# Residual base by a TensorE product in all three attentions, copied out by ScalarE

## The edit

The product of the identity with the base XB starts the accumulation that the projection ends, so the bank holds the residual sum. ScalarE copies it out beside the other parts, from a third column block of `flipped`, which has three buffers now; VectorE takes its statistics from that copy. GpSimd adds the epsilon for the first five batches, and it does the multiplication of `late_query`. The first attention issues its scores ahead of the flips as the others do, while `slots` still deals its banks in the order of before, the flips first; ScalarE makes all four exponentials of a batch in a row.

```diff
@@ -161,8 +160,8 @@
     def wait_flip_read(self, pe, i):
 
         pe.wait_ge(self.flipped_copied, i + 2)
-        if i >= 3:
-            pe.wait_ge(self.residual_ready, i - 2)
+        if self.late and 1 <= i <= HB:
+            pe.wait_ge(self.late, i)
 
     def wait_bank(self, pe, what, i, g=0):
 
...
@@ -281,7 +280,7 @@
     PT = att[:].rearrange("p (i g j t) -> p i g j t", i=2, g=G, j=J)
     PTk = att[:, 0:6 * G * T].rearrange("p (i g j t) -> p i g j t", i=2, g=G, j=3)
     mxp = sb("mxp", [128, 3, G, 32]); negsel = sb("negsel", [128, J, T], BF16); selc = sb("selc", [128, J])
-    flipped = sb("flipped", [128, 2, 2 * T])
+    flipped = sb("flipped", [128, 3, 3 * T])
     outT = sb("outT", [128, 2, T]); rs = sb("rs", [128, 2, H]); oN = sb("oN", [128, 2, D])
     R = sb("R", [128, B, D]); st = sb("st", [128, B, 6]); mv = sb("mv", [128, B, 2]); ve = sb("ve", [128, B]); rstd = sb("rstd", [128, B])
     ve4 = sb("ve4", [128, B]); rstd4 = sb("rstd4", [128, B])
...
@@ -540,7 +539,9 @@
         def attention_pool(at, later=None):
 
             for b in range(B):
-                pool.wait_ge(at.eps_ready, b + 1)
+                pool.wait_ge(at.var_ready, b + 1)
+                if b < EPS_BY_POOL:
+                    step(P_.tensor_scalar(out=ve[:, b:b + 1], in0=mv[:, b, 1:2], scalar1=EPS, scalar2=None, op0=ALU.add))
                 P_.tensor_tensor(out=rstd[:, b:b + 1], in0=ve[:, b:b + 1], in1=neg_half[:, 0:1], op=ALU.pow)\
                     .then_inc(at.rstd_ready, 1)
                 if later:
...
@@ -602,6 +603,11 @@
         for b in range(HB, B):
             n = slice(b * H, (b + 1) * H)
             P_.tensor_tensor(out=hr1[:, n], in0=hvar[:, n], in1=half_bh[:, 0:H], op=ALU.pow).then_inc(event("q_rstd"), 1)
+            pool.wait_ge(event("q_rstd"), b - HB + 1)
+            aring.wait_copied(pool, "q2.1")
+            q = qc[:, b, :].rearrange("p (h d) -> p h d", d=HD)
+            P_.tensor_tensor(out=q, in0=q, in1=hr1[:, n].rearrange("p (h o) -> p h o", o=1).to_broadcast([128, H, HD]), op=ALU.mult)\
+                .then_inc(event("q_normed"), 1)
         quarters = iter(range(4))
 
         def value_quarter():
...
@@ -697,7 +703,7 @@
 
             for i in range(-1, B + 4):
                 if 0 <= i < B:
-                    exponentials(i, range(G) if at.packed and i + 2 < B else (0, 1))
+                    exponentials(i, range(G) if i + 2 < B else (0, 1))
                 if 0 <= i - 1 < B:
 
                     act.wait_ge(at.pv_done, i)
...
@@ -998,29 +1006,22 @@
                              rstds[0:rows].rearrange("p (n o) -> p n o", o=1).to_broadcast([rows, B * H, HD]),
                              ALU.mult).then_inc(event(done), 1)
 
+        def residual(r):
+            return flipped[:, r % 3, 2 * T:3 * T]
+
         def statistics(at, r):
-            dve.wait_ge(at.residual_ready, r + 1)
-            step(V_.bn_stats(st[:, r, :], R[:, r, :]))
-            step(V_.bn_aggr(mv[:, r, :], st[:, r, :]))
-            V_.tensor_scalar(ve[:, r:r + 1], mv[:, r, 1:2], EPS, None, ALU.add).then_inc(at.eps_ready, 1)
+            dve.wait_ge(at.flipped_copied, r + 5)
+            step(V_.bn_stats(st[:, r, :], residual(r)))
+            ins = V_.bn_aggr(mv[:, r, :], st[:, r, :])
+            if r >= EPS_BY_POOL:
+                step(ins)
+                ins = V_.tensor_scalar(ve[:, r:r + 1], mv[:, r, 1:2], EPS, None, ALU.add)
+            ins.then_inc(at.var_ready, 1)
 
         def apply(at, b):
             dve.wait_ge(at.rstd_ready, b + 1)
-            V_.tensor_scalar(at.Xout[:, b, :], R[:, b, :], mv[:, b, 0:1], rstd[:, b:b + 1],
+            V_.tensor_scalar(at.Xout[:, b, :], residual(b), mv[:, b, 0:1], rstd[:, b:b + 1],
                              ALU.subtract, ALU.mult).then_inc(at.x_ready, 1)
-
-        def residual(at, r):
-
-            i = r + 3
-            dve.wait_ge(at.proj_ready, r + 1)
-            if i < B + 2:
-                dve.wait_ge(at.flipped_copied, i + 2)
-            if at.late and i <= HB:
-                dve.wait_ge(at.late, i)
-            if r == 0 and not at.masked:
-                dve.wait_ge(at.xb_ready, 2 if at.late else 1)
-            V_.tensor_tensor(R[:, r, :], at.XB[:, r, :], PS[:, at.bank("flip", i), 2 * T:3 * T], ALU.add)\
-                .then_inc(at.residual_ready, 1)
 
         def out_heads(at, n):
             return PS[:, at.out_bank(n), 0:2 * T].rearrange("p (u w) -> p u w", u=H // 2)[:, :, 0:2 * (HD + 1)]\
...
@@ -1051,8 +1052,6 @@
 
             for i in range(B, B + 4):
                 r, b, n = i - 3, i - 4, i - 1
-                if r < B:
-                    residual(at, r)
                 if n < B:
                     normalise(at, n, inverse(at, n))
                 if r < B:
...
@@ -1082,16 +1081,11 @@
             for i in range(-2, B):
                 ahead, done, added, left = i + 2 < B, 0 <= i - 1, 0 <= i - 3, 0 <= i - 4 < B - 5
                 b, n, r = i - 4, i - 1, i - 3
-                if added and not at.packed:
-                    residual(at, r)
                 if ahead:
                     maximum(i + 2, 0)
-                    if at.packed:
-                        maximum(i + 2, 1)
+                    maximum(i + 2, 1)
                 if done:
                     inverted = inverse(at, n)
-                if ahead and not at.packed:
-                    maximum(i + 2, 1)
                 if done:
                     normalise(at, n, inverted)
                 if i in middle:
...
@@ -1100,8 +1094,6 @@
                     maximum(i + 2, 2)
                     maximum(i + 2, 3)
                     remainder(i + 2, 0)
-                if added and at.packed:
-                    residual(at, r)
                 if left:
                     apply(at, b)
                 if ahead:
...
@@ -1205,31 +1197,20 @@
                              t.rearrange("p (n o) -> p n o", o=1).to_broadcast([128, HB * H, HD]),
                              ALU.mult).then_inc(dring.copied, 1)
 
-        def late_query(b):
-
-            dve.wait_ge(event("q_rstd"), b - HB + 1)
-            aring.wait_copied(dve, "q2.1")
-            q = qc[:, b, :].rearrange("p (h d) -> p h d", d=HD)
-            V_.tensor_tensor(q, q, hr1[:, b * H:(b + 1) * H].rearrange("p (h o) -> p h o", o=1).to_broadcast([128, H, HD]),
-                             ALU.mult).then_inc(event("q_normed"), 1)
-
         def first_half_between(at):
 
-            residual(at, 5)
             statistics(at, 5)
+            normalise(at, 7, inverse(at, 7))
             query_variances(0)
             apply(at, 4)
-            normalise(at, 7, inverse(at, 7))
             first_queries()
-            residual(at, 6)
             statistics(at, 6)
-            residual(at, 7)
             statistics(at, 7)
             apply(at, 5)
             apply(at, 6)
 
         attention_vector(at1, {-1: weights2, 0: key_variances, 1: weights5, 5: keys_normed}, ending=first_half_between)
-        attention_vector(at2, {-1: lambda: query_variances(1), **{b - HB: lambda b=b: late_query(b) for b in range(HB, B)}},
+        attention_vector(at2, {-1: lambda: query_variances(1)},
                          {-2: lambda: apply(at1, B - 1)})
 
 
...
@@ -1641,9 +1622,11 @@
                 bank = at.bank("flip", i)
                 if 0 <= i - 3 < B:
                     r = i - 3
+                    if r % HB == 0 and not at.masked:
+                        pe.wait_ge(at.xb_ready, r // HB + 1 if at.late else 1)
+                    M_(PS[:, bank, 2 * T:3 * T], ident[:], at.XB[:, r, :], start=True, stop=False)
                     pe.wait_ge(at.flipped_copied, r + 4)
-                    M_(PS[:, bank, 2 * T:3 * T], flipped[:, (r + 2) % 2, T:2 * T], at.Wo, start=True, stop=True)\
-                        .then_inc(at.proj_ready, 1)
+                    ins = M_(PS[:, bank, 2 * T:3 * T], flipped[:, (r + 2) % 3, T:2 * T], at.Wo, start=False, stop=True)
                 if at.late and 1 <= i <= HB:
                     pe.wait_ge(event("q_normed"), i)
                     nc.tensor.transpose(PS[:, bank, 3 * T:4 * T], qc[:, HB + i - 1, :], ident[:])
...
@@ -1653,8 +1636,7 @@
                 if 0 <= i - 2 < B:
                     pe.wait_ge(at.normed, i - 1)
                     ins = nc.tensor.transpose(PS[:, bank, T:2 * T], oN[:, (i - 2) % 2, :], ident[:])
-                if i < B + 2:
-                    ins.then_inc(at.flipped_ready, 1)
+                ins.then_inc(at.flipped_ready, 1)
 
             scores(0)
             opening[1]()
...
@@ -1669,7 +1651,7 @@
                     opening[4]()
                 if 0 <= i - 1 < B:
                     weigh(i - 1)
-                if at.packed and i + 2 < B:
+                if i + 2 < B:
                     scores(i + 2)
                 if i < B + 3:
                     flips(i)
...
@@ -1677,8 +1659,6 @@
 
                     pe.wait_ge(at.exp_ready, G * min(i, B))
                     middle[i]()
```

(26 more changed lines are left out.)

## What the kernel has to compute

```python
x = _layernorm(x + _L0_attn_ref(x, ...), axis=-1)          # first attention: 128 keys
x = _layernorm(x + _L0_xattn_ref(x, ctx_1024, ...), axis=-1)   # second: 77 keys
...
x = _layernorm(x + _L1_xattn_ref(x, ctx_1024, ctx_1024, mask, ...), axis=-1)   # third: 77 keys, masked

def _L0_attn_ref(x, ...):
    ...
    attn = softmax(einsum('bhqd,bhkd->bhqk', q, k) / sqrt(8))
    out = einsum('bhqk,bhkd->bhqd', attn, v)
    out = out @ w_out + b_out
    return residual + out
```

## Baseline

| what | before |
|---|---|
| median of 3 runs | 391.08 us (389.5 to 392.7) |
| the profiled execution | 389.95 us, span 388.1 us |
| TensorE busy | 354.7 us, 91% |
| VectorE, ScalarE, GpSimd busy | 277.1, 210.6, 145.3 us |
| chain that ended last | TensorE 77%, VectorE 12%, ScalarE 5% |
| TensorE busy in 39 to 45 us (first attention) | 5.51 of 6 us |
| TensorE busy in 92 to 98 us (second) | 5.84 of 6 us |
| TensorE busy in 272 to 278 us (third) | 5.83 of 6 us |

### Profiler output for the unedited kernel

The page is one execution under the profiler, slowest core; times in us unless marked ns, Lnnn a source line. Parts: engine busy times, 40 slices in busy tenths (PEclk is TensorE's granted clock), DMA queues, the critical chain, the costliest instruction groups (busy, mean ns, idle before and its releaser), DMA issues.

```text
span 388.1 us, 9573 instructions
## 1 busy us (share of the span) xinstructions
PE 354.7 (91%) x3793; PEld 237.8 (61%) x3793; DVE 277.1 (71%) x711; ACT 210.6 (54%) x427; POOL 145.3 (37%) x127
## 2 busy tenths in 40 slices
PE   4988888799989899989999998999998999999991
PEld 2655666467748465657777767466764566666671
DVE  6898787769758978887999977755765445454446
ACT  2855568775762629899999930144454521222210
POOL 5948972483451600077899951100111000000002
PEclk9999999999999999999999999999999999999997
DMA  6436100000000030412233420810000000000001
GB/s 171 90 73 32 10 3 1 4 2 3 3 2 0 3 18 2 128 41 90 82 117 104 106 12 3 279 49 3 2 5 2 0 0 0 2 1 0 2 0 54
DMA packets 36520, 14.52 MB, mean 37 GB/s; under 512 B 26164, under 2 KB 33773, under 8 KB 36477
## 3 DMA queue, kind: packets, MB, share of 16 engines
q1 hardware_dynamic: 35178, 13.21, 14.7%
q10 hardware_dynamic: 1299, 0.71, 0.6%
HBM read 12.63 MB, written 0.57 MB: 34 GB/s over the span
## 4 chain that ended last, share of the span: by engine, by line
PE 77%; DVE 12%; ACT 5%; issue 3%; POOL 1%; DMA 1%; POOLq 0%; DVEq 0%
PE PS L2058 10%; PE PS L2157 7%; PE PS L2161 7%; PE PS L2188 7%; PE PS L1634 6%; PE PS L1607 5%; PE PS L2045 5%; PE PS L1583 5%; DVE mxp L1069 4%; PE PS L1540 4%; PE PS L1850 2%; PE PS L1535 2%; PE PS L1546 2%; PE PS L1602 2%; PE PS L1645 2%
## 5 line engine op out<-in xcount | busy, mean ns | idle before, releaser
L695 ACT ACTIVATE att<-PS 103x384 f32<-103x384 f32 (+1 forms) x96 | 43.9, 527 | 33.2 <-PE PS L1613 33.2
L1069 DVE TENSOR_REDUCE mxp<-PS 128x4 f32<-128x308 f32 (+1 forms) x96 | 47.6, 539 | 19.8 <-PE PS L1583 19.6
L934 ACT ACTIVATE kM<-PS 128x512 f32<-128x512 f32 x32 | 19.1, 597 | 55.4 <-PE PS L2157 55.4
L538 POOL TENSOR_TENSOR rstd<-ve,neg_half 128x4 f32<-128x4 f32 x6 | 6.2, 1026 | 104.3 <-DVE ve L964 104.3
L1479 DVE TENSOR_TENSOR big<-kM,PS 128x512 f32<-128x512 f32 x32 | 21.9, 688 | 27.3 <-PE PS L2161 26.0
L1395 DVE TENSOR_TENSOR_SCAN big<-big,PS 128x768 f32<-128x768 f32 x22 | 38.2, 1746 | 2.5 <-PE PS L2045 2.2
L544 POOL TENSOR_TENSOR rstd<-ve,neg_half 128x1 f32<-128x1 f32 x24 | 14.3, 594 | 67.8 <-DVE ve L1005 67.8
L2157 PE MATMUL PS<-xT,V 128*128 128x512 f32 x64 | 33.0, 596 | 1.2 <-DVE xT L1467 0.8
L2161 PE MATMUL PS<-xT,V 128*128 128x512 f32 x64 | 32.7, 592 | 0.0
L2188 PEld LDWEIGHTS PS<-big 128*128 128x128 f32 x256 | 29.7, 192 | 3.3 <-issue 3.3
L2188 PE MATMUL PS<-big 128*128 128x128 f32 x256 | 29.7, 275 | 0.0
(11 more groups left out here) (361 smaller groups left out, 812.4 us busy)
## 6 DMA issues: line engine op xcount, KB each, us to landing
kM<-Cdram SPq DMA_DIRECT2D x6, 384.0 KB, 3.5
XH<-Cdram SPq DMA_DIRECT2D x5, 384.0 KB, 3.5
xT<-Cdram SPq DMA_DIRECT2D x5, 384.0 KB, 3.9
V<-in_L_ffn_Wg SPq DMA_DIRECT2D x1, 1024.0 KB, 5.9
V<-in_L_ffn_Wu SPq DMA_DIRECT2D x1, 1024.0 KB, 8.5
out_x<-X SPq DMA_DIRECT2D x2, 256.0 KB, 2.3
ctxN<-in_ctx ACTq DMA_DIRECT2D x1, 308.0 KB
X<-in_x SPq DMA_DIRECT2D x1, 256.0 KB, 3.6
```

The source lines that it names most:

```text
L695: A_((PTk if at.packed else PT)[0:at.kt, i % 2, g], bank4(at.bank("exp", i, g), at.kt)[:, 0:nt, :], ACT.Exp, scale=at.scale).then_inc(at.e ...
L1069: V_.tensor_reduce(mxp[:, b % 3, g, 0:J], PS[:, at.bank("max", b, g), 0:J * nk].rearrange("p (j k) -> p j k", j=J), axis=AX.X, op=ALU.max) ...
```

## Expected

TensorE was taken to set the pace where the change acts. Second attention 2.9, third 2.3 and first 2, less 1.5 us for VectorE's tails, made +5.7 us, rounded down to +5: 396 us, between 392 and 400.

## Measured

Slower: a run takes 0.72% more time than it did.

The changed kernel takes 393.88 us (median of 16 runs, 392.33 to 395.61) against 390.91 us for the kernel before in the same runs. The ratio is 1.0072, with a 95% interval of 1.0054 to 1.0090: slower by 2.8 us by the ratio and 3.0 us by the medians. The profiled execution took 395.03 us, so it is one of the slower ones, and the profile of before (389.95 us) one of the faster; the spans of the two profiles are therefore 5.0 us apart.

A forecast was written before the change was run, and what follows sets the result against it.

The forecast's parts named there:

- The likeliest case, +5 us: Whole kernel: the sum of +5.7 us, rounded down to +5 since gaps may swallow products; slower by over 1% had chance 0.73.
- a product of this shape takes 0.42 us: All three attentions: price of each added product of identity and residual base; 24 add some 10 us of TensorE work.
- TensorE without a gap: Second attention: chain has no gap, so five batches pay full price, 2.1 us, plus about 0.8 us in its tail.
- the mechanism in the first attention: First attention: scores ahead hide the maximum, but shifted scores wait for ScalarE's copy; about 0.5 us more per base batch, 2 us.
- VectorE's shorter tails: Ends of the attentions: VectorE, relieved of the residual add and most epsilons, gives back some 1.5 us.
- Third attention: Third attention: five batches at about 0.3 us, 1.5 us, and 0.8 us in the tail; 2.3 us in the sum.
- The way to the other side: Base product runs in existing gaps; hidden maximum gives the first attention 0.6 us for each of eight batches; about 388 us.

## Review

### Why the prediction was right in its direction and range, and wrong in its prices

**The main cause, as shown.** The loss comes from 24 new products of the identity with the residual base on TensorE, the engine that sets the pace in all three attentions. With the product left out of the changed kernel the time was that of the kernel before (ratio 0.9998, against 1.0072 with it), and with the product alone added to the kernel before the ratio was 1.0101. Two kernels that have the flips ahead of the scores in the first attention, as before, and everything else of the change, give the same price: 1.0049 with the product, 0.9976 without, 0.73% or 2.9 us. In the profiles that pair differs by 0.64 us up to the end of the first attention, 0.92 in the second and 0.67 in the third.

**The balance.** Product +2.9 us; the new order of the first attention +0.9 us (1.0072 against 1.0049 with the product, 0.9998 against 0.9976 without; the intervals overlap, but the step shows it, 5.47 us against 5.19); the rest, with the residual add off VectorE, -0.9 us (0.9976, interval to 1.0001). The sum is the measured +2.9 us. This split depends on the order in which the parts are taken: starting from the product alone (1.0101, 1.0069 to 1.0132), the product costs 3.9 us and the rest gives 2.0 us back (1.0049, 1.0016 to 1.0082); the intervals of these two ratios overlap.

**Forecast: 396 us, 392 to 400, slower. Measured: 393.88 us.** Direction and range held. The likeliest case, +5 us, was nearly twice the measured +2.8 us, and the 0.73 given to a loss of over 1% was too much, as the whole interval (0.54% to 0.90%) lies under 1%. That the two profiles lie 5.0 us apart is luck: 1.04 us of it is in a stretch that the change doesn't touch.

**Mis-sized: "a product of this shape takes 0.42 us".** One product is a pair of matmul instructions in the profile, and the 0.42 us was read from the first pair of full-width ones after the scores. In the changed kernel the new pair takes that 0.42 us and the projection behind it only 0.22 us, so the price of one more is 0.22 us. TensorE's busy time rose by 5.0 us (354.7 to 359.7) and not by 10. The pieces of the chain are cut at modelled ends; from start to start the two pairs take 0.32 and 0.23 us (273.60, 273.92 and 274.15 us in the timeline of the changed kernel), so a part of the 0.42 us was never a time that a further product could cost. The Trainium skill, in "TensorE: Matmul & The Clock Gate", section "Step-by-step: what each phase is for", says that one product drains while the next streams in, so that products back to back cost less than one by itself. The trace agrees in so far as a pair behind a pair takes 0.22 us; but the first pair is not by itself either, it follows the scores without idle time, so no run here shows that the drain is what it pays for.

**Wrong: the second attention as "TensorE without a gap".** In the chain of before that held from 84.23 us to 94.83 us, and not for the rest: waits for a maximum of 0.48 us with a handover of 0.14 us stand at 79.76, 83.62 and 95.21 us. The forecast also had five products between the first and the last shifted scores where there are four. The last of the three waits took in a whole product. Before:

```profile
95.21 0.48 DVE mxp L1069
95.69 0.14 issue
95.83 0.92 PE PS L1607 x24
```

and after, with the product ahead and no wait:

```profile
96.16 0.42 PE PS L1627 x2
...
97.23 0.87 PE PS L1588 x24
```

The four steps with a product took 4.01, 3.95, 3.83 and 3.13 us instead of 3.86, 3.88, 3.86 and 3.04. So even in the stretch without a wait a product cost 0.15 and 0.07 us and not 0.22: before, the shifted scores stood behind 0.06 and 0.03 us without work and took 0.92 us, and behind the product they follow at once and take 0.85 us. From the first to the last shifted scores the stage grew from 25.82 us (73.05 to 98.87) to 26.11 us (74.25 to 100.36), 0.29 us where 2.1 was forecast. Its tail, in whose chain no wait for VectorE stands, grew from 8.38 to 9.18 us: four products at about 0.2 us, 0.80 us in all. That is the forecast number, though by luck: with five of eight products counted ahead of the tail, the forecast left three for it, at more than 0.22 us each.

**Right: the mechanism in the first attention.** The forecast said that scores ahead of the flips hide the maximum, but that the shifted scores then wait for ScalarE's copy, since the bank of the flips is dealt first, and that scores wait for the second exponentials. Both waits stand in the chain. Three steps with a base took 5.46, 5.47 and 5.47 us instead of 4.98, 4.97 and 4.98, the 0.5 us that was forecast; the two steps before them, without a base, took 4.68 and 4.86 instead of 4.65 and 4.90. The parts, which the forecast did not give, were 0.22 us of product and 0.27 us of order. From the second shifted scores to the last the stage grew by 1.59 us (from 27.77 us, 26.62 to 54.39, to 29.36 us, 26.55 to 55.91), where 2 was forecast. With the banks dealt as they are filled the copy left the chain and the step fell to 4.93 us, under the 4.97 us of before although it holds the product.

**Mis-sized: VectorE's shorter tails, 1.5 us.** VectorE's busy time fell by 7.8 us. From the last shifted scores of the first attention to the end of the key copies the time fell only from 15.28 us (54.39 to 69.67) to 14.95 us (55.91 to 70.86), 0.33 us, and most of that goes with the new order: without product and with the old order it took 15.17 us (54.43 to 69.60). In that kernel the three tails together are 0.1 us shorter than before (15.28, 8.38 and 8.00 us against 15.17, 8.48 and 7.93), and its median is 0.5 us lower, 0.9 us by the ratio.

**Third attention.** Forecast +2.3 us; the profile shows +1.68 us, which is near by luck. The kernel with the product and the old order of the first attention runs the same work here as the changed kernel, and took only 0.34 us more than the kernel before, and 0.67 us more than the same kernel without the product. The changed kernel took 1.34 us more than that one. Of this, 1.06 us is idle time of TensorE that no wait explains, told below; behind the first of the two gaps stands a wait of 0.44 us for a maximum.

**The way to the other side, 388 us,** had the product run in gaps and the hidden maximum gain 0.6 us a batch. The first half came true in part of the second attention, where four products cost 0.29 us. The second did not: with the product out, the step of the new order was still 5.23 us, longer than 4.97.

### What to carry to other kernels

Work moved from an engine with slack to the one that sets the pace is paid there, save where it fills a wait: 5.0 us more on TensorE cost about 2.9 us, and 7.8 us less on VectorE bought 0.9 us with the product out and 2.0 us with it in, neither clear of noise. Price an added matmul by one in the middle of a run, not by the first after a change of shape, and look at every step of a stage for waits before calling it gapless. When the order of work changes and the order in which buffers are dealt does not, look for the new wait at the buffer that was dealt too early.

### What the runs showed of the hardware that was not expected

TensorE stands still at places in the third attention without a wait that the profile shows. The timeline of the changed kernel, TensorE's rows (start us, us, line, operation, idle before):

```profile
266.69 0.41 PE L1615 MATMUL PS<-att,V 103*32 103x128 f32 x4 [0.65 <-issue]
...
272.87 0.80 PE L1564 MATMUL PS<-kM,qT 32*128 32x308 f32 x8 [0.41 <-issue]
```

The two gaps are 1.06 us together, one inside a group of products and one between the mask products and the scores, where the profile of before has no gap of this size. With the banks of the first attention dealt as they are filled there is one of 0.38 us at 266.13 us in the same group, and with the product alone added to the kernel before one of 0.37 us at 265.10 us; the profiles of the kernel before, of the two without the product and of the one with the old order have none of this size there (the last has one of 0.17 us). What they come from was not tried. All four end 2.3 to 2.6 us after a packet of the profile's DMA queue q8, of the kind "instruction", starts (264.17 and 270.25 us in the changed kernel, 264.19 and 263.15 us in the other two), but such packets come about every 5 us and most have no gap behind them, so this is a lead and not a cause. With one profile for each kernel it also stays open how often the gaps come; they may be a part of why the product alone cost 4.4 us by the medians, more than the 2.0 to 2.8 us that were expected of it.

The granted clock of one unchanged stretch differs from execution to execution. In the ranking of tokens the changed kernel's profile ran 1.04 us longer at a mean clock of 0.88, and the kernel with the old order and no product, 0.67 of full clock from 135 to 139 us, 1.06 us longer. The state-space stage took 91.37 to 91.40 us in five profiles, and 92.86 us and 92.99 us in the two whose clock was below full there (0.93 from 147 to 160 us without the product, 0.98 from 160 to 236 us with the banks dealt as filled). Differences of less than 1.5 us between single profiles of this kernel are therefore read by stages and not by spans.
